# A state-space layer with experts: dt and u staged together, four gate slots, the experts' SiLU in place

### What is the reference?

```python
xn = layernorm(x)
h = layer_norm(xn) * ln_g + ln_b
xs, z, dt_raw, res, Bm, Cm, sg = split(h @ in_proj.T)
xc = silu(causal_conv(xs) + conv_b); dt = softplus(dt_raw); u = dt * xc
hstate[t] = exp(dt[t] * A) * hstate[t-1] + u[t] * Bm[t]     # 128 channels x 16 states
y[t] = sum_states(hstate[t] * Cm[t]) + xc[t] * D
s[t] = mean_channels(hstate[t]) * sigmoid(sg[t])
attn = concat(groupnorm(y) * silu(z), s) @ out_proj.T + res + xn
gate = top2_of_softmax(xn @ centroids.T + bias)
ffn = xn + sum_e(gate[e] * (Wr[e] @ xn + br[e])) + shared(xn)
out = x + attn * silu(ffn)
```

### What does the change do?

dt and u of a sequence stand side by side in one tile `duv` (one sequence, where there were two slots). From pair 4 on, `stage` copies the 16 rows of a pair, dt and u together, to 16 partitions that lie 4 apart in `staged`, and `spread_du` spreads both to the ring in one transfer with rows of 4 KB. SyncE's order around pairs 4 to 7 is new. There are four slots for the gates. The experts' SiLU is written over its input, `fv`, and over `zl` for the last sequence. On GpSimd, at pair 6 the gate of z and the next input product change places around the outputs, and in the last sequence `times_g` and `plus_x` of the sequence before move behind the last state product. In the last sequence TensorE's `state_mean(b, 1)` and `out_proj(b - 1)` move from pair 5 to pair 4, and `out_y(b - 1)` behind the experts of pair 5.

```diff
-GR = 3
+GR = 4
-        dtv = sb("dtv", [128, 2 * L])
-        uv = sb("uv", [128, 2 * L])
+        duv = sb("duv", [128, 2, L])
+        dtv, uv = duv[:, 0, :], duv[:, 1, :]
+        staged = sb("staged", [128, 2, L])
-        dt_sp = sb("dt_sp", [128, RING, L])
-        u_sp = sb("u_sp", [128, RING, L])
+        du_sp = sb("du_sp", [128, RING, 2, L])
+        dt_sp, u_sp = du_sp[:, :, 0, :], du_sp[:, :, 1, :]
+        def f_at(b):
+            return fv if b < B - 1 else zl
...
+            def channels(P, part):
+                w, j = divmod(P % NP, NQ)
+                return duv[32 * j + w:32 * j + 32:2, part]
+            def stage(P):
+                eng.wait_ge(S["dtv_rdy"], P // NP + 1)
                 eng.wait_ge(S["uv_rdy"], P // NP + 1)
+                if P >= 2 * RING:
+                    eng.wait_ge(S[f"du_in{P % RING}"], 16 * (P // RING - 1))
+                eng.dma_start(staged[32 + P % RING:96:4, :, :], channels(P, slice(0, 2))).then_inc(
+                    S[f"staged{P % RING}"], 16)
+            def spread_du(P):
+                eng.wait_ge(S[f"staged{P % RING}"], 16 * (P // RING))
+                eng.wait_ge(S["da_rdy"], 2 * (P - RING + 1))
+                eng.wait_ge(S["db_first"], P - RING + 1)
+                eng.wait_ge(S["db_second"], P - RING + 1)
+                rows = staged[32 + P % RING:96:4, :, :].rearrange("p k t -> p (k t)").unsqueeze(1).to_broadcast(
+                    [PC, PS, 2 * L])
+                eng.dma_start(du_sp[:, P % RING, :, :].rearrange("p k t -> p (k t)"), rows).then_inc(
+                    S[f"du_in{P % RING}"], 16)
...
             for P in range(RING):
-                spread_dt(P)
+                spread_first_dt(P)
             for P in range(1, RING):
-                spread_u(P)
+                spread_first_u(P)
+            stage(RING)
             gates_to_dram(0)
-            spread_dt(RING)
-            spread_u(RING)
+            stage(RING + 1)
+            spread_du(RING)
...
-                if 0 < P < PAIRS - RING:
-                    spread_dt(P + RING)
-                    spread_u(P + RING)
-                if p == 4 and b < B - 1:
-                    spread_rows(b + 1)
-                if p == 6 and b < B - 1:
+                if p == 5 and after:
+                    spread_du(P + 3)
+                    stage(P + 5)
+                if p == 6 and after:
                     gates_to_dram(b + 1)
-                if p == 7 and b < B - 1:
-                    for G in expert_pairs(b, 6):
+                    spread_du(P + 4)
+                    stage(P + 5)
+                    spread_c_rows(b + 1)
+                if p < 4 and P:
+                    spread_du(P + RING)
+                if p < 3 and P:
+                    stage(P + RING + 1)
+                for G in expert_pairs(b, p):
+                    if G + GR < (b + 1) * NP:
                         spread_gates(G + GR)
-                if p != 6 or b == B - 1:
-                    for G in expert_pairs(b, p):
-                        if G + GR < PAIRS:
-                            spread_gates(G + GR)
+                if p == 7 and after:
+                    for G in range((b + 1) * NP, expert_pairs(b, p)[-1] + GR + 1):
+                        spread_gates(G)
+                        if G == (b + 1) * NP:
+                            spread_du(P + 4)
+                if p == 5 and after:
+                    spread_du(P + 4)
+                if p == 7 and after:
+                    stage(P + 5)
+                if p == 4 and after:
+                    stage(P + 4)
+                    stage(P + 5)
+                    spread_b_rows(b + 1)
...
             def softplus(n):
-                if n > 1:
-                    pool.wait_ge(S["da_rdy"], 2 * NP * (n - 1))
-                    pool.wait_ge(S["uv_rdy"], n - 1)
+                for P in range(n * NP - RING, n * NP):
+                    pool.wait_ge(S[f"staged{P % RING}"], 16 * (P // RING))
...
+                    if p == 6 and after:
+                        z_silu(b)
-                    if P + 2 < PAIRS:
+                    if P + 2 < PAIRS and not (p == 6 and after):
                         input_product(P + 2)
-                    if p == (7 if after else 6) and before:
+                    if p == 7 and before and after:
                         times_g(b - 1)
-                    if p == 7 and not after:
-                        plus_x(b - 1)
                     if P < PAIRS - 1:
                         outputs(P)
+                    if p == 6 and after:
+                        input_product(P + 2)
...
             tt("last_hc_pool", hc[:, P % HCR, 0, :], hs[:, P % RING, 0, :], c_row[:, b % 2, 0, :], ALU.mult)
+            times_g(b - 1)
+            plus_x(b - 1)
             f_silu(b)
```

More of the change, by code:

```diff
@@ L105, in mamba_moe @@
         c_row = sb("c_row", [128, 2, 2, L])
-        g_rows = sb("g_rows", [E, L])
+        g_rows = staged[0:E, 0, :]
+        br = staged[0:E, 1, 0:D]
         bc_rows = sb("bc_rows", [64, L])
@@ L204, in hcols, with wait_spread @@
             return slice(n % KEEP * XP + KW - 1, (n % KEEP + 1) * XP)
+        def wait_spread(eng, P, part):
+            if P < RING:
+                eng.wait_ge(S[f"{part}_in{P}"], 16)
+            else:
+                eng.wait_ge(S[f"du_in{P % RING}"], 16 * (P // RING))
         block = ctx.enter_context(nc.Block())
@@ L220, in _ @@
             eng.dma_start(wr[:, :, :], w_r).then_inc(S["wr_in"], 16)
[L221 to L231, removed]
+            eng.dma_start(br, b_r).then_inc(S["br_in"], 16)
@@ new lines, in channels, with spread_first_dt, spread_first_u @@
+            def channels(P, part):
+                w, j = divmod(P % NP, NQ)
+                return duv[32 * j + w:32 * j + 32:2, part]
+            def spread_first_dt(P):
+                eng.wait_ge(S["dtv_rdy"], 1)
+                eng.dma_start(dt_sp[:, P, :], channels(P, 0).unsqueeze(1).to_broadcast([PC, PS, L])).then_inc(
+                    S[f"dt_in{P}"], 16)
+            def spread_first_u(P):
+                eng.wait_ge(S["uv_rdy"], 1)
+                eng.dma_start(u_sp[:, P, :], channels(P, 1).unsqueeze(1).to_broadcast([PC, PS, L])).then_inc(
+                    S[f"u_in{P}"], 16)
@@ L254, in gates_to_dram @@
                 eng.wait_ge(S["g_rows_rdy"], n + 1)
-                eng.dma_start(gates[n], g_rows[:, :]).then_inc(S["gates_out"], 16)
+                eng.dma_start(gates[n], g_rows).then_inc(S["gates_out"], 16)
             def spread_gates(G):
@@ L279, in spread_rows, with spread_c_rows @@
                 if n > 1:
+                    eng.wait_ge(S["b1_rdy"], n - 1)
+                else:
+                    eng.wait_ge(S["wx_rdy"], 1)
+                eng.dma_start(b1_row, bc[n, PS:DS, :].unsqueeze(0).to_broadcast([PC, PS, L])).then_inc(S["b1_in"], 16)
+            def spread_c_rows(n):
+                if n > 1:
                     eng.wait_ge(S["hc_rdy"], (n - 1) * NP)
-                eng.wait_ge(S["b1_rdy"], n - 1) if n > 1 else eng.wait_ge(S["wx_rdy"], 1)
-                eng.dma_start(b1_row, bc[n, PS:DS, :].unsqueeze(0).to_broadcast([PC, PS, L])).then_inc(S["b1_in"], 16)
                 for k in range(2):
@@ L744, in gates_out @@
                     act.wait_ge(S["ffn_done"], (n - 1) * NP + 1)
-                go("g_rows_rdy", g_rows[:, :], work[0:E, 0:L], ACT.Copy)
+                go("g_rows_rdy", g_rows, work[0:E, 0:L], ACT.Copy)
             def decay(P):
                 p = P % NP
-                act.wait_ge(S[f"dt_in{P % RING}"], 16 * (P // RING + 1))
+                wait_spread(act, P, "dt")
                 if P == 0:
@@ L800, in sequence @@
                         ln2(n)
-                    if p == 1 and before:
-                        experts_sigmoid(b - 1)
                     if p == 3 and after:
@@ L832, in sequence @@
                         h_out(n)
+                    if p == 1 and before:
+                        experts_sigmoid(b - 1)
                     if p == 2 and after:
@@ L933, in softplus @@
                 pool.wait_ge(S["sp_ln"], n + 1)
-                if n > 1:
-                    pool.wait_ge(S["da_rdy"], 2 * NP * (n - 1))
-                    pool.wait_ge(S["uv_rdy"], n - 1)
-                tt("dtv_rdy", dtv[:, slot(n)], spp[:, :], sp[:, :], ALU.add)
+                for P in range(n * NP - RING, n * NP):
+                    pool.wait_ge(S[f"staged{P % RING}"], 16 * (P // RING))
+                if n == 1:
+                    for P in range(RING):
+                        pool.wait_ge(S[f"dt_in{P}"], 16)
+                pool.wait_ge(S["uv_rdy"], n)
+                tt("dtv_rdy", dtv, spp[:, :], sp[:, :], ALU.add)
             def x_silu(n):
@@ L948, in x_dt @@
                 pool.wait_ge(S["dtv_rdy"], n + 1)
[L949 to L952, removed]
+                for P in range(n * NP - RING, n * NP):
+                    pool.wait_ge(S[f"staged{P % RING}"], 16 * (P // RING))
+                if n == 1:
```

(26 more changed lines are left out.)

51 lines of the change are left out of this document (21 added, 30 removed).

### What did one profiled run look like?

The page is one execution under the profiler, slowest core; times in us unless marked ns, Lnnn a source line. Parts: engine busy times, 40 slices in busy tenths (PEclk is TensorE's granted clock), DMA queues, the critical chain, the costliest instruction groups (busy, mean ns, idle before and its releaser), DMA issues.

```text
span 193.8 us, 2609 instructions
## 1 busy us (share of the span) xinstructions
PE 165.9 (86%) x660; PEld 68.6 (35%) x660; DVE 160.7 (83%) x291; ACT 123.0 (63%) x228; POOL 152.9 (79%) x114
## 2 busy tenths in 40 slices
PE   7998889969549999989977996699968787699892
PEld 5652644323122544423324342223412323232151
DVE  3487899699379999999799499999996999999063
ACT  3779894978438686788946659768347441555310
POOL 1031499999956969999969989999999997776940
PEclk9999999999957999999999999999999999999999
DMA  5969999969999899939994899879988999600101
GB/s 148 279 257 222 223 236 272 283 185 219 261 321 238 241 301 276 263 71 246 272 275 129 274 289 294 244 145 273 295 231 267 281 290 327 238 3 2 54 0 54
DMA packets 20334, 42.54 MB, mean 219 GB/s; under 512 B 2352, under 2 KB 5056, under 8 KB 20192
## 3 DMA queue, kind: packets, MB, share of 16 engines
q1 hardware_dynamic: 20320, 42.38, 78.8%
HBM read 24.48 MB, written 1.38 MB: 133 GB/s over the span
## 4 chain that ended last, share of the span: by engine, by line
DMA 17%; DVE 11%; issue 10%; SPq 7%; POOL 6%; PE 5%; DVEq 0%; POOLq 0%
DMA gates<-g_rows 9%; DMA g_bc<-gates 9%; POOL hc L893 3%; DVE hs L417 3%; DVE xg L428 3%; SPq L228 3%; DVE db L399 2%; PE f_ps L1109 2%; SPq L264 2%; SPq L251 1%; POOL dtv L893 1%; SPq L285 1%; PE y_ps L1158 1%; POOL o L893 1%; DVE yv L436 1%
## 5 line engine op out<-in xcount | busy, mean ns | idle before, releaser
L1109 PE MATMUL f_ps<-xg,wr 128*128 128x512 f32 x128 | 64.1, 629 | 20.0 <-DVE xg L428 20.0
L893 POOL TENSOR_TENSOR hc<-hs,c_row 128x1024 f32<-128x1024 f32 (+1 forms) x32 | 74.6, 2330 | 3.1 <-DVE hs L417 3.0
L417 DVE TENSOR_TENSOR_SCAN hs<-da_ps,db 128x512 f32<-128x512 f32 x64 | 74.6, 1207 | 2.8 <-ACT da_ps L584 2.4
L584 ACT ACTIVATE da_ps<-dt_sp,a_neg 128x512 f32<-128x512 f32 x64 | 42.5, 682 | 18.1 <-DVE hs L417 17.8
L428 DVE TENSOR_TENSOR xg<-g_bc,xn_ps 128x1024 f32<-128x1024 f32 x32 | 38.3, 1203 | 11.8 <-DMA g_bc<-gates 11.7
L893 POOL TENSOR_TENSOR db<-u_sp,b_row 128x512 f32<-128x512 f32 x31 | 39.6, 1277 | 10.5 <-DMA u_sp<-uv 10.4
L1109 PEld LDWEIGHTS f_ps<-xg,wr 128*128 128x128 f32 x128 | 23.1, 195 | 58.6 <-DVE xg L428 36.1
L399 DVE TENSOR_TENSOR db<-u_sp,b_ps 128x512 f32<-128x512 f32 x31 | 21.0, 679 | 0.0
L1118 PE MATMUL s_ps<-hs,cst 128*32 128x512 f32 x128 | 18.9, 604 | 0.0
L1139 PE MATMUL y_ps<-hc,cst 128*32 128x512 f32 x124 | 15.3, 596 | 0.0
L1078 PE MATMUL s_ps<-hpad,wx 128*128 128x512 f32 x24 | 11.1, 605 | 0.0
(11 more groups left out here) (172 smaller groups left out, 241.8 us busy)
## 6 DMA issues: line engine op xcount, KB each, us to landing
g_bc<-gates SPq DMA_DIRECT2D x32, 512.0 KB, 7.2
dt_sp<-dtv SPq DMA_DIRECT2D x32, 256.0 KB, 7.7
u_sp<-uv SPq DMA_DIRECT2D x31, 256.0 KB, 7.9
c_row<-bc SPq DMA_DIRECT2D x6, 256.0 KB, 5.0
x_tok<-in_x SPq DMA_DIRECT2D x4, 256.0 KB, 6.6
wr<-in_w_r SPq DMA_DIRECT2D x1, 1024.0 KB, 8.9
x_ch<-in_xT SPq DMA_DIRECT2D x4, 256.0 KB, 8.8
b_row<-bc SPq DMA_DIRECT2D x3, 256.0 KB, 4.2
```

Of the source, the lines that this page charges most:

```text
L417: inc(dve.tensor_tensor_scan(hs[:, P % RING, k, :], da_ps[:, k * L:(k + 1) * L], db[:, P % DBR, k, :], 0.0, ALU.mult, ALU.add), "scan_done")
L584: act.activation(dst, src, func, **kw).then_inc(S[name], 1)
L893: pool.tensor_tensor(dst, a, b, op).then_inc(S[name], 1)
L1109: mm = pe.matmul(f_ps[:, :], wr[:, e, :], xg[:, G % XG, k, :], start=False, stop=(e == E - 1))
```

### How long did it take before?

| | kernel before |
|---|---|
| median of 3 runs | 195.29 us |
| profiled execution: own time / span | 195.62 us / 193.8 us |
| busy: PE, DVE, ACT, POOL | 165.9, 160.7, 123.0, 152.9 us |
| transfers: packets, bytes, mean rate | 20334, 42.54 MB, 219 GB/s |
| share of 16 transfer engines' span, main queue | 78.8% |
| mean granted TensorE clock | 0.982 |

### What happened to the run time?

Slower: a run takes 3.1% more time than it did.

| | before | after |
|---|---|---|
| median | 196.1 us of 4 runs (193.48 to 197.56) | 200.62 us of 4 runs (198.91 to 201.47) |
| ratio to before, 95% interval | 1 | 1.031 (1.016 to 1.046) |
| profiled execution: own time / span | 195.62 / 193.8 us | 201.23 / 199.5 us |
| busy: PE, DVE, ACT, POOL | 165.9, 160.7, 123.0, 152.9 us | 168.3, 162.1, 122.1, 153.3 us |
| main queue: packets, bytes, share of 16 engines' span | 20320, 42.38 MB, 78.8% | 17184, 44.22 MB, 78.2% |

The kernel became some 3% slower; whether by more than 2% the interval leaves open. The engines do nearly the same work (VectorE is busy 160.7 and 162.1 us, GpSimd 152.9 and 153.3 us); they wait more.

A forecast was written before the change was run, and what follows sets the result against it. From about 25 to 180 us VectorE's scans and GpSimd's products, both fed by one transfer queue, were taken to set the time. 195.3 - 5 (gates) - 2 (end) + 1 (staging) = 189.3, say 189 us, range 183 to 195.

The forecast's parts named there:

- Five of the 11.7 us of VectorE's wait for gates: VectorE's six waits for the broadcast gates, 11.7 us in all, between about 25 and 180 us: about 5 us to go.
- The additions moved behind the last state product: GpSimd's end: addition of x and product with g move behind the last state product; at least 1.3, perhaps 2.5, taken 2 us.
- The queue was to be shorter: Transfer queue: two 256 KB spreads, each 7.7 to 7.9 us to landing, fused into one of the same bytes; no separate size.
- Staging was to cost 1 us: Turns of the sequences, where staging comes between u and its spread: extra waits, plus 1 us in all.
- The new order: Turn of a sequence: gate rows' store, 9.34 us in flight, issued ahead of its pair's spread; no size of its own.
- The rival: Staged copy queues 8.2 us; 3 us exposed at each of three turns, no gates gain: about 202 us; slower by over 2%: 0.11.

### Why was the prediction wrong?

The prediction was 189 us, the sum 195.3 - 5 - 2 + 1: 5 us less waiting for gates, 2 us at the end, and 1 us more for the staging. The kernel took 200.62 us against 196.1, ratio 1.031 (1.016 to 1.046). The main cause is the new way of spreading dt and u: copy, fused spread and new order together put the scans of the last pair 8.7 us later (185.32 us, against 176.58 us in a kernel that has all the rest of the change and spreads as before). The rest of the change gains, 0.987 of the time before (0.974 to 0.9997), nearly all of it behind the last scan. In the terms of the sum the profiles show about +0.5 in place of -5, -3.65 in place of -2, and +8.7 in place of +1.

- **Five of the 11.7 us of VectorE's wait for gates were to go.** The wait could go and did, where the new spreading was left out and the fourth slot, the SiLU in place and the engines' order were kept: 11.7 to 2.1 us. The time did not follow: the last scans began at 176.58 us instead of 176.04. The prediction saw that GpSimd was busy nearly throughout and still counted 5 us. In the full change, moreover, the new spreading brought most of the wait back, to 9.8 us. *A wait's length is not its price.*
- **The additions moved behind the last state product were to gain 2 us.** Right in mechanism, undersized: VectorE's wait for the last y fell from 5.17 to 1.54 us, and the stretch from the last scans to VectorE's end from 15.43 to 11.78 us, 3.65 us. Ahead of the last product stood not only the addition of x (1.28 us) but also the product with g (1.27 us) and GpSimd's wait of 2.76 us before it; the prediction named all three and put them at 2 us together.
- **The queue was to be shorter, with two spreads fused into one transfer of the same bytes.** The spreads did land sooner, in a median of 4.8 us after issue instead of 7.7 to 7.9, but because SyncE issued them later: with the copies a pair earlier the same spread took 7.7 us and the last scans came sooner (182.71 us). The fusing was counted as a gain; in each of three pairs of kernels that differ in it alone, the last scans came some 3 us later with it (2.76, 3.65, 2.84 us). How it costs is open. In one transfer dt cannot set out before u's slot is free too, but without copies SyncE stood for that slot only 1.1 us in all.
- **Staging was to cost 1 us, at the turns.** This is the step that failed most. A copy was priced by where its own result is first needed, at the turn of a sequence. But the spread of *every* pair from the fifth on waits for its copy, and the one who waits is SyncE, which issues everything else in program order. The diff showed it: `spread_du` begins with a wait on `staged`. The trace has 22 such stops, 59.3 us in all, and no transfer in flight for 11.3 us between 25 and 160 us (1.6 us without copies). In two pairs of kernels that differ in the copies with their waits alone, the last scans came 3.9 and 4.7 us later with them (1.6 and 2.4 points of the ratio).
- **The new order** was to bring the gates' store ahead of the spreads. At the same turn, near 96 us, the store still took 7.58 us on the path (before 9.34 us). In two comparisons the last scans came 1.2 and 2.1 us later with the new order, too little against the differences between executions to show a cost.
- **The rival** named in the prediction, a copy that lands as late as the gates' store (8.2 us), some 3 us of it exposed at each of three turns, and about 202 us, had the right side, nearly the right time, and a right part, a copy that its spread must wait for. It erred in its place and size: not only the first spread of a sequence is held up, and a copy landed in a median of 3.7 us. That its time came so near is in part luck, since the copies cost some 4 us and not 9, and the fused spread, which it leaves out, most of the rest.

How the copies' own cost divides between the stops of SyncE and the work that they add is not proven. That such stops can cost is shown: put into the kernel before, without any copy, 22 stops of 60.2 us in all made it 8% slower (1.081, 1.062 to 1.100). For the changed kernel four profiles allow an estimate. With the copies issued a pair earlier the time without any transfer in flight, between 25 and 160 us, fell from 11.3 to 4.6 us, with the copies on ScalarE's queue to 4.1 us, and with no copies to 1.6 us; the last scans began at 185.32, 182.71, 182.63 and 181.44 us. By that, some 2.6 us of the 3.9 us go with the empty queue, though SyncE still stood 39.5 and 60.3 us in front of copies, and some 1.2 us with the rest. The times of these kernels (198.87 and 198.71 us against 200.62) have intervals that overlap. With eight slots for copies the wait fell to 2.2 us, but the rows had another place, and the kernel took 1.078 of the time before. The parts of the sum from order, fusing and copies are each near the uncertainty of one comparison; their sum is not.

### What carries over to other kernels?

A wait in an engine that issues transfers in program order holds up everything behind it: count how often it stands in the loop, not only where its own data is first needed, and then look for the time in which no transfer is in flight. Among the four kernels here that differ in the copies alone it went with the cost better than the sum of the waits. A shorter time from issue to landing, or a lower share of the queue, can mean that the queue is fed later; look at when transfers are issued, and whether the queue runs dry. And before a wait is booked as a gain, ask which engine would be the next to hold the work up: 9.6 us less waiting on VectorE brought the last scans no earlier (176.58 us against 176.04), with GpSimd busy for 138.3 of the 151.6 us from 25 us to the last scans.

### What did the runs show of the hardware?

A second queue did not let a small copy overtake: 64 KB issued by ScalarE took a median of 6.0 us to landing while SyncE's queue carried the large transfers, and 5.6 us on SyncE's own queue, when those landed about as late (spreads in 7.5 and 7.7 us). That agrees with the Trainium skill, "DMA: Bandwidth & Descriptors", section "Issuing engines are not separate DMA queues", by which transfers of all issuing engines run on the same 16 transfer engines and interleave there.

Not every transfer moves bytes equally fast. In the slices from 72 to 84 us of the changed kernel, a spread began at up to 423 GB/s but went at 191 to 246 GB/s for most of its time, and the broadcast of gates behind it at 396 to 423 GB/s. In the kernel before with an added wait ahead of each pair's spreads, where dt and u go straight from rows two partitions apart, most slices of a spread were at 191 to 219 GB/s (80 to 86 us in 40 slices of 0.15 us):

```profile
GB/s 382 382 437 410 410 382 410 191 55 55 82 218 205 191 205 191 205 218 219 205 219 218 191 218 205 150 191 164 383 300 355 437 437 328 355 355 219 137 109 137
```

The Trainium skill, "SBUF — State Buffer", section "Door 1: The DMA port swizzle", has a transfer's rate depend on how many of 16 ports its partitions reach, and its map gives the 16 rows of a direct spread 8 ports and the staged rows all 16. The trace agrees at most in part: the staged rows went faster at the start of a spread, little faster for most of it, and nowhere near twice as fast over the whole of it; rows of 4 KB in place of 2 KB differ as well.
